# A decoder layer's q, k and v projections as seven block products, in a stage of their own

**Trace summary.** One profiled execution on the slowest core, in us unless ns is written; L12 is line 12 of the kernel. 1 busy time (PEld: TensorE's weight loads), 2 busy tenths in 40 slices (PEclk: granted clock), 3 DMA queues, 4 the chain that ended last, 5 costly groups with the idle time before them and its releaser, 6 DMA issues.

```text
span 1703.5 us, 31506 instructions
## 1 busy us (share of the span) xinstructions
PE 1663.3 (98%) x10528; PEld 1507.8 (89%) x10528; DVE 1166.4 (68%) x2869; ACT 801.0 (47%) x2288; POOL 416.0 (24%) x352
## 2 busy tenths in 40 slices
PE   6999999999999999999999999999999999999997
PEld 5899999999999999999999999899888888888886
DVE  7777877887787787778778777888953323323246
ACT  4556555655655565565556556555631111111112
POOL 5322422332242224225222422422200000000002
PEclk8999999999999999999999999999999999999999
DMA  6411211121112112111211211111220110110102
GB/s 205 169 44 35 80 49 44 36 94 32 44 56 74 36 45 94 32 44 38 93 32 44 98 32 32 45 36 32 103 82 5 70 74 0 74 74 0 74 0 99
DMA packets 52280, 100.27 MB, mean 59 GB/s; under 512 B 5024, under 2 KB 42016, under 8 KB 49440
## 3 DMA queue, kind: packets, MB, share of 16 engines
q1 hardware_dynamic: 50352, 77.94, 14.3%
q10 hardware_dynamic: 1904, 22.02, 3.3%
HBM read 73.73 MB, written 26.21 MB: 59 GB/s over the span
## 4 chain that ended last, share of the span: by engine, by line
PE 87%; DVE 8%; ACT 2%; issue 1%; DMA 1%; DVEq 0%; POOL 0%; SPq 0%; ACTq 0%; POOLq 0%
PE proj L386 29%; PE ctx L466 18%; PE middle L503 9%; PE proj L503 9%; PE middle L455 4%; PE middle L523 4%; PE ctx L523 4%; PE ctx L436 4%; PE middle L415 3%; DVE rounded L682 2%; DVE pair_value L689 2%; PE middle L457 2%; DVE probs L764 1%; PE proj L446 1%; DVE code_bits L702 1%
## 5 line engine op out<-in xcount | busy, mean ns | idle before, releaser
L386 PE MATMUL proj<-x_parts,rounded 128*128 (+1 forms) x4608 | 582.5, 285 | 11.7 <-DVE rounded L682 11.7
L386 PEld LDWEIGHTS proj<-x_parts,rounded 128*128 128x128 f32 x4608 | 567.5, 192 | 18.7 <-DVE rounded L682 7.4
L466 PE MATMUL ctx<-rounded 128*128 128x512 f32 x1536 | 364.7, 393 | 1.5 <-DVE rounded L682 1.5
L466 PEld LDWEIGHTS ctx<-rounded 128*128 128x128 f32 x1536 | 283.5, 188 | 59.5 <-issue 1.8
L682 DVE TENSOR_TENSOR rounded<-proj,rounded 128x512 fp32r<-128x512 f32 (+2 forms) x256 | 150.6, 589 | 208.5 <-ACT rounded L533 207.3
L588 ACT ACTIVATE probs<-probs,neg_max 128x128 f32<-128x128 f32 x512 | 199.6, 391 | 191.6 <-DVE neg_max L769 191.6
L689 DVE COPY_PREDICATED pair_value<-code_bits,pair_value 128x1344 f32<-128x1344 uint8 (+2 forms) x192 | 223.1, 1162 | 0.1
L605 ACT ACTIVATE pair_value<-code_bits 128x336 f32<-128x336 uint8 x512 | 198.3, 470 | 42.8 <-DVE code_bits L702 40.2
L326 POOL TENSOR_TENSOR pair_value<-pair_value,absmax_sb 128x336 f32<-128x336 f32 x64 | 58.1, 908 | 603.1 <-DVE pair_value L689 603.1
L336 POOL TENSOR_TENSOR probs<-probs,row_inv 128x512 f32<-128x512 f32 x128 | 139.1, 1089 | 223.3 <-DVE row_inv L775 223.3
L533 ACT ACTIVATE rounded<-proj 128x512 fp32r<-128x512 f32 (+2 forms) x256 | 130.1, 509 | 121.1 <-PE proj L386 120.7
(11 more groups left out here) (67 smaller groups left out, 2088.5 us busy)
## 6 DMA issues: line engine op xcount, KB each, us to landing
ffn_parts<-pair_value SPq DMA_DIRECT2D x64, 336.0 KB, 3.1
rounded<-ffn_parts ACTq DMA_DIRECT2D x7, 3072.0 KB, 10.1
raw<-w_qkv SPq DMA_DIRECT2D x23, 512.0 KB, 5.0
code_sb<-codes SPq DMA_DIRECT2D x64, 168.0 KB, 2.2
absmax_sb<-absmax SPq DMA_DIRECT2D x128, 84.0 KB, 2.8
raw<-w_o SPq DMA_DIRECT2D x8, 1024.0 KB, 7.8
acc<-xT SPq DMA_DIRECT2D x7, 512.0 KB, 9.5
out<-acc SPq DMA_DIRECT2D x3, 1024.0 KB, 4.3
```

The source lines that it names most:

```text
L386: mm = nc.tensor.matmul(dst, w_parts[:, s, unit, k, col:col + P], x_parts[:, m, k, bass.ds(b * N, N)], start=(k == 0 and n == 0), stop=(k ...
L466: mm = nc.tensor.matmul(CTX[tt][:, 0:D], o_parts[:, s, h, tt * P:(tt + 1) * P], wo_parts[:, m, h, :], start=(h == 0 and n == 0), stop=(h = ...
```

**Timings so far.**

| what | before |
|---|---|
| time, median of 3 runs | 1706.8 us (1704.85 to 1707.34) |
| span of the profiled execution | 1703.5 us |
| busy PE / DVE / ACT / POOL | 1663.3 (98%) / 1166.4 (68%) / 801.0 (47%) / 416.0 us (24%) |
| chain that ended last | PE 87%, DVE 8%, ACT 2%, DMA 1% |
| granted TensorE clock, 45 to 1700 us | 1.00 |
| 0 to 40 us: PE busy | 23.93 us |
| 40 to 1245 us (attention): PE / DVE / ACT / POOL busy | 1191.08 / 970.02 / 708.26 / 378.76 us |
| 1245 to 1700 us (feed-forward): PE / DVE / ACT busy | 448.26 / 167.97 / 73.32 us |
| a load of 512 KB of projection weights, issue to landing | 5.0 us, median |
| a load of 3072 KB of expanded weights, issue to landing | 10.1 us, median |

**Task.**

```python
q = (x @ wq.T).reshape(B, N, N_Q, HD).transpose(0, 2, 1, 3)   # k and v likewise, N_KV heads
s = jnp.einsum('bhgnd,bhmd->bhgnm', qg, k) * scale            # qg: q in 8 groups of 4 heads
s = jnp.where(mask, s, -inf)                                  # j <= i and i - j < 64
p = jax.nn.softmax(s, axis=-1)
o = jnp.einsum('bhgnm,bhmd->bhgnd', p, v)
x = layernorm(x + o.reshape(B, N, N_Q * HD) @ wo.T)
g = x @ Wg.T; u = x @ Wu.T                                    # Wg, Wu, Wd: code[q] * absmax
x = layernorm(x + (silu(g) * u) @ Wd.T)
```

**Modification.** The kernel has three stages. In the first, the 40 query and key tiles and the 8 value heads are computed for all tokens as products of 2x2 blocks: sums of weight blocks (S1 to S4) and of token blocks (T1 to T4) are formed, seven block products replace eight, and the results are combined by copies and additions. There are 28 rounds: 20 for q and k with 512 columns per matmul, 8 for v with 256. A round is seven slots of two sides; TensorE shares three PSUM banks a side among the slots. Results are stored to device memory. In the second stage 64 attention steps load q, k and v from there, split them again, and work on three steps at once: scores of step n, probabilities and context of n-1, output projection of n-2. v is computed in the layout in which it is used, so that it is not turned. The third stage is the feed-forward part as before. The code chunks are 48 of 448 columns instead of 64 of 336; 26 of them are expanded in the first stage, 22 in the third, none in the second. All loops are unrolled.

```diff
-            def project(dst, unit, col, b, last_sem, by_halves=False):
-                for k in range(KT):
-                    if by_halves and k % HALF == 0:
-                        pe.wait_ge(x0_lo, k // HALF + 1)
-                        pe.wait_ge(w_lo if k else w_half_lo, 1)
-                    for n, (s, m) in enumerate(PASSES):
-                        mm = nc.tensor.matmul(dst, w_parts[:, s, unit, k, col:col + P],
-                                              x_parts[:, m, k, bass.ds(b * N, N)],
-                                              start=(k == 0 and n == 0), stop=(k == KT - 1 and n == 2))
...
+SLOTS = 7
+BANK_OF = "abacaac"
+UNITS = [("qk", 0), ("v", 0), ("v", 1)] + [("qk", n) for n in range(1, QK_UNITS)]
+ROUNDS = []
+for tq_ in range(2):
+    for n_, (kind_, _) in enumerate(UNITS):
+        u_ = tq_ * len(UNITS) + n_
+        ROUNDS += [(u_, "qk", 0, True)] if kind_ == "qk" else [(u_, "v", 0, False), (u_, "v", 1, True)]
+UPT = len(UNITS)
+R = len(ROUNDS)
...
+        qk_scr = nc.dram_tensor("qk_scr", [B, P, TILES, N], F32, kind="Internal").ap()
+        v_scr = nc.dram_tensor("v_scr", [T, G * P], F32, kind="Internal").ap()
...
+            w_raw = sb("w_raw", [P, 2, 2, 512], F32, st)
+            w_tmp = sb("w_tmp", [P, 2, 512], F32, st)
+            s_sb = sb("s_sb", [P, 2, 3, 512], F32, st)
+            c_sb = sb("c_sb", [P, 2, 2048], F32, st)
+            wc = sb("wc", [P, SLOTS, 2, 2, 256], F32R, st)
+            xc = sb("xc", [P, SLOTS, 2, 2, 512], F32R, st)
...
+        A11, A12, A21, A22 = (w_raw[:, c, k, :] for c in range(2) for k in range(2))
+        S1, S2, S3, S4 = w_tmp[:, 0, :], w_tmp[:, 1, :], A21, A12
+        W_FACTOR = [A11, A12, S2, S1, S3, A22, S4]
+        W_BLOCK = {0: 0, 1: 1, 5: 3}
+        W_SUM = {2: 2, 3: 1, 4: 3, 6: 4}
+        BY_DVE = (0, 1, 2)
+        X11, X12, X21, X22 = (x_raw[:, k, t, :] for k in range(2) for t in range(2))
+        T1, T2, T3, T4 = x_tmp[:, 0, :], x_tmp[:, 1, :], X12, x_tmp[:, 2, :]
+        X_FACTOR = [X11, X21, T2, T1, T3, T4, X22]
+        X_BLOCK = {0: 0, 1: 2, 6: 3}
+        X_SUM = {2: 2, 3: 1, 4: 3, 5: 4}
...
         @block.sync
         def _(sp):
...
+            def load_w(u, c, k):
+                n = 2 * c + k
+                if u > 0 and n == 0:
+                    sp.wait_ge(wc_lo, len(BY_DVE) * u)
+                    sp.wait_ge(wc_lo_too, (SLOTS - len(BY_DVE)) * u)
+                sp.dma_start(w_raw[:, c, k, :],
+                             w_units[u % UPT].rearrange("p (n c) -> p n c", n=4)[:, n, :]).then_inc(w_loaded[n], 16)
...
+            def store_quads(r):
+                u, kind, jj, _ = ROUNDS[r]
+                tq, n = u // UPT, UNITS[u % UPT][1]
+                for side in range(2):
+                    sp.wait_ge(c21_done, 2 * r + side + 1)
+                    sp.wait_ge(c_added, 6 * r + 4 + side + 1)
+                    if kind == "qk":
+                        t0 = 4 * n + 2 * side
+                        sp.dma_start(qk_scr[4 * tq:4 * tq + 4, :, t0:t0 + 2, :].rearrange("b p t n -> p b (t n)"),
+                                     c_sb[:, side, :].rearrange("p (b m) -> p b m", b=4)).then_inc(c_stored[side], 16)
+                    else:
+                        rows = v_scr.rearrange("(q t j p) c -> q j p t c", q=2, t=2, j=4)
+                        sp.dma_start(rows[tq, 2 * jj + side][:, :, n * 512:(n + 1) * 512],
+                                     c_sb[:, side, 0:1024].rearrange("p (t m) -> p t m", t=2)).then_inc(c_stored[side], 16)
...
+            def load_qkv(n):
+                g, b = divmod(n, B)
+                if n >= 2:
+                    sp.wait_ge(qkv_lo, 4 * (n - 2) + 4)
+                stored = SWITCH if n < 2 else R
+                for side in range(2):
+                    sp.wait_ge(c_stored[side], 16 * stored)
+                sp.dma_start(qk_raw[n % 2][:, :, :], qk_scr[b, :, 5 * g:5 * g + 5, :]).then_inc(qk_loaded[n % 2], 16)
+                for w in range(3):
+                    row = b * N + w * QB
+                    sp.dma_start(v_raw[n % 2][:, w, :], v_scr[row:row + P, g * P:(g + 1) * P]).then_inc(v_loaded[n % 2], 16)
...
+            for r, (u, _, _, last) in enumerate(ROUNDS):
+                if last and u + 1 < 2 * UPT:
+                    for c in range(2):
+                        for k in range(2):
+                            load_w(u + 1, c, k)
...
+                f = P1_CHUNK.get(r)
+                if f is not None:
+                    load_codes(f + 1)
+                    park(f)
+                    load_absmax(f + 1)
...
+                store_quads(r)
...
+        @block.tensor
+        def _(pe):
+            def products(r):
+                u, kind, jj, last = ROUNDS[r]
+                for slot in range(SLOTS):
+                    for side in range(2):
+                        if side == 0:
+                            pe.wait_ge(*wc_lo_counts(u, slot))
+                            pe.wait_ge(xc_lo, SLOTS * (u // UPT) + slot + 1)
+                        if slot == 0 and r > 0:
+                            pe.wait_ge(c21_done, 2 * (r - 1) + side + 1)
+                        if slot in (2, 4, 5):
+                            pe.wait_ge(s_copied, 6 * r + 2 * (2, 4, 5).index(slot) + side + 1)
+                        if slot == 3 and r > 0:
+                            pe.wait_ge(c_added, 6 * (r - 1) + 4 + side + 1)
+                        if slot == 6:
+                            pe.wait_ge(c_added, 6 * r + 2 + side + 1)
+                        to = P1_BANK[side][BANK_OF[slot]]
+                        for k in range(2):
+                            for n, (s, m) in enumerate(PASSES):
+                                first = slot in (0, 1, 3) and k == 0 and n == 0
+                                if kind == "qk":
+                                    mm = nc.tensor.matmul(to, wc[:, slot, s, k, side * P:side * P + P],
+                                                          xc[:, slot, m, k, :], start=first, stop=(k == 1 and n == 2),
+                                                          skip_group_check=True)
+                                else:
+                                    j = 2 * jj + side
+                                    mm = nc.tensor.matmul(to[:, 0:256], xc[:, slot, s, k, j * P:j * P + P],
+                                                          wc[:, slot, m, k, :], start=first, stop=(k == 1 and n == 2),
+                                                          skip_group_check=True)
+                        mm.then_inc(product, 1)
...
+            for r in range(R):
+                if r == R - 1:
+                    scores(0, 0, score[0])
+                products(r)
+            for n in range(STEPS + 2):
+                if 0 < n < STEPS:
+                    scores(n, 0, score[0])
+                if 0 <= n - 2:
+                    if n == STEPS + 1:
+                        for t in range(4):
+                            turn_x1(t)
+                    project_out(n - 2, 0)
+                if n < STEPS:
+                    if n == 0:
+                        pe.wait_ge(c21_done, 2 * R)
+                        pe.wait_ge(c_added, 6 * R)
+                    scores(n, 1, score[1])
+                if 0 <= n - 1 < STEPS:
+                    turn_probs(n - 1)
+                if 0 <= n - 2:
+                    project_out(n - 2, 1)
+                if 0 <= n - 1 < STEPS:
+                    context(n - 1)
...
+        @block.scalar
...
+            def split_w(u, slot):
+                if slot in W_BLOCK:
+                    act.wait_ge(w_loaded[W_BLOCK[slot]], 16 * u + 16)
+                else:
+                    act.wait_ge(s_made, 4 * u + W_SUM[slot])
+                if u > 0:
+                    act.wait_ge(product, product_count(LAST_ROUND_OF[u - 1], slot, 1))
+                copy(wc_part(slot, HI), W_FACTOR[slot]).then_inc(wc_hi, 1)
...
+            def keep(r, nth, slot):
+                for side in range(2):
+                    act.wait_ge(product, product_count(r, slot, side))
+                    if nth == 1 and r > 0:
+                        act.wait_ge(c_added, 6 * (r - 1) + 4 + side + 1)
+                    cols = 512 if ROUNDS[r][1] == "qk" else 256
+                    copy(s_sb[:, side, nth, 0:cols], P1_BANK[side]["a"][:, 0:cols]).then_inc(s_copied, 1)
...
+            def pair_values(f, first, end):
+                if first == 0:
+                    act.wait_ge(bits_ready, f + 1)
+                    if f > 0:
+                        act.wait_ge(parked_sem, 16 * f)
+                for k in range(first, end):
+                    base, slope = code_lines()[k]
+                    pair = nc.scalar.activation(pair_value[:, k, :], code_bits[:, 0, :], ACT.Copy, bias=base, scale=slope)
+                if end == 8:
+                    pair.then_inc(pairs_ready, 1)
...
+            for r, (u, _, _, last) in enumerate(ROUNDS):
+                f = P1_CHUNK.get(r)
```

(250 more changed lines are left out.)

1097 lines of the change are left out of this document (505 added, 592 removed).

**Forecast.** TensorE bounds the old kernel (busy 98%); in the new one, waits on other engines were to set the first two stages. Start and first stage 620, second stage 730, feed-forward with tails 485: 1835 us, range 1700 to 1930.

**Effect.** The kernel now needs 20.6% more time.

| | before | after |
|---|---|---|
| time, median | 1705.8 us | 2056.2 us |
| ratio, 95% interval | | 1.2056 (1.2041 to 1.2072) |
| span of the profiled execution | 1703.5 us | 2055.0 us |

The kernel became slower by a fifth. The first fence is the page after the change: busy time of each engine, then the granted clock in 40 slices. The second is the table by stretches, one for each stage; its columns are the stretch and its length, busy us (and instructions) of PE, PEld, DVE, ACT and POOL, the mean granted clock, the DMA share and GB/s.

A forecast was written before the change was run, and what follows sets the result against it.

The forecast's parts named there:

- both chains: Stages one and two: waits behind ScalarE, VectorE and the weight load set the time, some 620 and 730 us.
- matmuls counted at full clock: TensorE's work in the new stages: 84 matmuls a round at 0.231 us, about 9.7 us a second-stage step.
- v rounds: First stage, 8 rounds with half the matmul time of the others: put at 13 to 17 us each.
- Slower, though matmul work falls by about 100 us: Whole kernel: slower 0.78; the other side, about 1600 us if TensorE stayed the bound, faster 0.2.
- the chain between ScalarE and VectorE: Second stage: copies, low parts, maxima and exponentials in order, about 11.4 us a step, some 730 us against TensorE's 620.
- the 10.8 us of instructions: Second-stage step: listed copies, low parts, maxima and exponentials of ScalarE and VectorE, a cycle without slack.
- hand-offs and the splits of the output weights: Second-stage step: allowance that takes the cycle from 10.8 to about 11.4 us.
- the single weight buffer ahead of the bank copies: First stage: next load (5 us and queue) falls inside the round, ScalarE waits; 19.4 us round becomes 22 to 26.
- Stores of the results: First stage: 2 MB of stores, behind which the next weight load queues; no size of its own.
- Feed-forward: nearly right: Third stage: keeps its 455 us, a few more with the expansion, plus tails: 485 us.

**Why the prediction was right in direction and wrong in size.**

The main cause of the slower time is two chains of work in which other engines, each taking its instructions in order, keep TensorE waiting: one in each of the new stages. With a second buffer for the weight blocks alone the changed kernel took 1921.6 us instead of 2056.2; with the second row maxima of the softmax moved ahead of the low parts of the probabilities alone, 1883.6 us; with both 1746.7 us. That is 309.6 of the 350.4 us that the change cost against 1705.8 us. With both, and the arithmetic of the 4-bit expansion cut to 32 of 448 columns, it took 1647.0 us.

The forecast was 1835 us, the sum of 620 us for the first stage, 730 for the second and 485 for feed-forward. They took 739, 815 and 501 us. So both chains were foreseen, and two steps of the sum failed: matmuls counted at full clock behind every wait, and v rounds priced too low.

- **Slower, though matmul work falls by about 100 us: right.** The kernel was to become faster only if both new stages hid everything else behind TensorE. They did not: TensorE's idle time rose from 40 to 353 us.
- **Second stage, the chain between ScalarE and VectorE: right mechanism, two terms missing.** The forecast put the cycle at about 11.4 us a step, 730 us for 64 steps; the steps took 12.5 us and the stage 815 us. The larger missing term is TensorE's own: the forecast took its work at full clock throughout and counted a gap as idle time alone. Right after a gap of 1.76 us, twelve matmuls took 4.45 us instead of 2.77, and the granted clock was 0.66 from 1111 to 1116 us, a mixture of its two levels of 1.2 and 2.4 GHz. TensorE then reached the turns of the probabilities late, and the chain waited for TensorE as well. This happened behind 38 of 63 such gaps. With the gap filled by matmuls that serve nothing, the step was 11.6 us and the stage 762 us (a single execution), so the slow matmuls were worth 53 of the 85 us by which the stage missed the forecast. The Trainium skill, "TensorE: Matmul & The Clock Gate", section "HAM oscillation — how this bites in real kernels", says that waits between pieces of work can drop TensorE to half rate, so that each piece starts slow; this trace agrees, with 4.45 beside 2.77 us, but not behind every gap.
- **Second stage, the smaller missing term, on VectorE.** neg_max, the last instruction of the row maxima, took 0.51 us on average where it took 0.17, each long one ending with a low part of q on GpSimd: 43 us over the stage, a part of which the slow steps hide behind the late turns. That GpSimd causes it is read from these rows; no run took the low parts of q away. So it is partly luck that the 11.6 us of the filled step lie near the forecast's 11.4: 0.7 of them are this term. The other 10.9 are the 10.8 us of instructions that the forecast had listed, and its allowance of 0.6 us for hand-offs and the splits of the output weights stood in for something else.
- **First stage, the single weight buffer ahead of the bank copies: right mechanism, size too small.** A query/key round was forecast at 22 to 26 us and took 26.5 on average (without the first, 38.3 us, and the last two, 45.1 and 19.3); the second buffer brought it to 20 us and the first stage from 739 to 601 us. Here, too, the matmuls behind the wait were slow: 24 took 8.85 us against 5.54 at full clock. In the last round but one TensorE waited 16.0 us for bank copies that ScalarE takes behind the splits of the first q, k and v reloaded from device memory, a wait that the forecast did not price.
- **First stage, rounds of v: the term most wrong.** They were forecast at 13 to 17 us; the eight took 22.1 on average (23.6 in the first four, from 47.0 to 141.4 us), 57 us above the middle of the forecast out of the 119 us that the first stage took more. They have half the matmul columns of a query/key round, the same wait for weights, and a whole chunk of the expansion, for which TensorE waited too. The second weight buffer alone brought them to 18.2 us; with it, the order of the maxima changed and the expansion made small, they took 13.4 us, within the forecast. The small expansion took 70 us off the first stage, from 602 to 532 us, 38 of them in the v rounds.
- **Stores of the results: next to no part of the loss.** VectorE waits for them in the trace, but a second result buffer moved the time only from 2056.2 to 2050.1 us, in a single execution.
- **Feed-forward: nearly right.** Forecast 485 us with the tails, measured 501. Its table values have one buffer, which must be parked before the next chunk starts; with a small expansion the stage took 473.5 us.
- **The range** of 1700 to 1930 us held neither the slow matmuls nor the v rounds.

**What to carry to other kernels.**

When work is taken from the busiest engine, count the next loop afresh: a chain of two engines that take their instructions in order sets the step as soon as it is longer than what is left, and one exchange of order (12.5 to 9.8 us a step on average here) can be worth more than the work that was saved. A wait in a trace is worth what the next wait behind it leaves: 48.8 us of waiting for stores, in 180 us of the first stage, were worth almost nothing, while a wait of 5.5 us for a single-buffered load, standing ahead of copies that free PSUM banks, cost 135 us over the run. Price a gap on TensorE at more than its length, since what follows it may run slow: here it did behind 38 of 63 gaps, 4.45 us for work of 2.77.

**What the runs showed of the hardware.**

Matmuls that only fill a gap made the kernel faster: 496 of them, ahead of 62 output projections, took 55.7 us off the 2056.2, measured in a single execution; the granted clock of their stage rose from 0.91 to 0.99.

VectorE and GpSimd can hold each other up. In the timeline of the changed kernel, three merges of a chunk take 4.12 us at 239.66 us, and 9.81 us while GpSimd works on sums of 1024 columns:

```profile
81.62 2.35 POOL L1048 TENSOR_TENSOR x_tmp<-x_raw 128x1024 f32<-128x1024 f32 x1
...
82.06 9.81 DVE L825 COPY_PREDICATED pair_value<-code_bits,pair_value 128x1792 f32<-128x1792 uint8 x3 [4.33 <-ACT pair_value L605]
...
84.05 4.12 POOL L1048 TENSOR_TENSOR x_tmp<-x_raw,x_tmp 128x1024 f32<-128x1024 f32 x1
...
88.14 3.21 POOL L1048 TENSOR_TENSOR x_raw<-x_raw 128x1024 f32<-128x1024 f32 x1
91.31 2.72 POOL L1048 TENSOR_TENSOR x_tmp<-x_raw,x_tmp 128x1024 f32<-128x1024 f32 x1
91.77 2.81 DVE L772 TENSOR_TENSOR wc<-w_tmp,wc 128x512 fp32r<-128x512 f32 x1
```

The low part at 91.77 us takes 2.81 us, and ends after the sum that started at 91.31; another of the same form, at 243.67 us, took 0.68. The same shows in the second stage, where it lengthens the chain: neg_max takes 0.17 us in the kernel before and up to 1.2 us in the changed one, and each of the 61 long ones ends within 0.1 us of the end of a low part of q on GpSimd. The Trainium skill, "SBUF — State Buffer", section "SBUF: two separate sides", says that the two engines share a pair of ports, held by one for a whole instruction; these rows agree, though no run here took GpSimd's sums or low parts away to test it.
